# Layer 1 of a two-layer graph network: transposes and all that follows them move one step closer to the sums

## What was changed

In layer 1 the lags of all parts behind agg and h are one smaller: on TensorE the transposes go from 3 to 2 and the products from 5 to 4; on VectorE the eviction hT goes from 4 to 3, the bias sum from 6 to 5 and the results from 7 to 6; on ScalarE aT goes from 4 to 3, squares and norms from 6 to 5 and the store from 8 to 7. The lags of gathers, picks, sums (1), agg (2) and h (2) stay. The order of the parts within a step, the buffers and the instructions themselves stay, and each engine has one step less.

```diff
...
 
 
             def layer1_step(i, u):
-                n = grp(i, u, 6)
+                n = grp(i, u, 5)
                 if n:
                     n, slot, r = n
 
...
                                               rstd1[:, bass.ds(n * T + j, 1)], nb1[:, bass.ds(n * T + j, 1)],
                                               ALU.mult, ALU.add)
                     ins.then_inc(S["o_h2"], 1)
-                n = grp(i, u, 4)
+                n = grp(i, u, 3)
                 if n:
                     n, slot, r = n
 
...
                     need(dve, S["o_mm"], n - 1)
                     V.tensor_scalar(hT[:, slot % 2, :], bank[6 + slot % 2][:, :], 0.0, None,
                                     ALU.max).then_inc(S["o_hT"], 1)
-                n = grp(i, u, 7)
+                n = grp(i, u, 6)
                 if n:
                     n, slot, r = n
 
                     dve.wait_ge(S["o_nrm"], n + 1)
                     V.reciprocal(inv[:, slot, :], nrm[:, slot, :]).then_inc(S["o_inv"], 1)
-                n = grp(i, u, 7)
+                n = grp(i, u, 6)
                 if n:
                     n, slot, r = n
                     dve.wait_ge(S["o_inv"], n + 1)
                     for j in range(T):
                         ins = V.scalar_tensor_tensor(x1[:, slot, j, :], x1[:, slot, j, :],
-                                                     inv[:, slot, j:j + 1], xb[:, eighth(u, 7), j, :],
+                                                     inv[:, slot, j:j + 1], xb[:, eighth(u, 6), j, :],
                                                      ALU.mult, ALU.add)
                     ins.then_inc(S["o_y"], 1)
 
...
             with dve.If(bad_n > 0):
                 general_vector(dve, 1)
             link(V.tensor_copy(bank[3][:, 0:P], iota[:, 0:P]))
-            rounds(dve, layer1_step, 7)
+            rounds(dve, layer1_step, 6)
 
 
         @block.tensor
...
                 m = grp(i, u, 1)
                 if m:
                     third = third_of(m[0])
-                n = grp(i, u, 5)
+                n = grp(i, u, 4)
                 if n:
                     n, slot, r = n
 
...
                                                    (aT[:, slot % 2, :], w1[:, 1, :])], S["o_mm"])
                 if m:
                     place = places(1, m[0])
-                n = grp(i, u, 3)
+                n = grp(i, u, 2)
                 if n:
                     n, slot, r = n
 
...
             pe.wait_ge(S["n_evac"], GROUPS)
             with pe.If(bad_n > 0):
                 general_products(pe, 1)
-            rounds(pe, layer1_step, 6)
+            rounds(pe, layer1_step, 5)
 
 
         @block.scalar
...
                         ins = A(agg[:, slot % 2, j, :], bank[4 + slot % 2][:, j * D:(j + 1) * D], ACT.Copy,
                                 scale=scale_of(2, n, j))
                     ins.then_inc(S["o_agg"], 1)
-                n = grp(i, u, 8)
+                n = grp(i, u, 7)
                 if n:
                     n, slot, r = n
                     act.wait_ge(S["o_y"], n + 1)
...
                 if g and eighth(u, 2 - REACH) == 0:
                     g, slot, r = g
                     repeat_first(S[f"r_in{slot}"], 64 * (r + 1))
-                n = grp(i, u, 6)
+                n = grp(i, u, 5)
                 if n:
                     n, slot, r = n
                     act.wait_ge(S["o_sum"], n + 1)
...
                         ins = A(junk[:, j, :], x1[:, slot, j, :], ACT.Square,
                                 accum_out=ss[:, slot, j:j + 1])
                     ins.then_inc(S["o_sq"], 1)
-                n = grp(i, u, 4)
+                n = grp(i, u, 3)
                 if n:
                     n, slot, r = n
 
                     act.wait_ge(S["o_tp"], n + 1)
                     need(act, S["o_mm"], n - 1)
                     A(aT[:, slot % 2, :], bank[slot % 2][:, :], ACT.Copy).then_inc(S["o_aT"], 1)
-                n = grp(i, u, 6)
+                n = grp(i, u, 5)
                 if n:
                     n, slot, r = n
                     act.wait_ge(S["o_sq"], n + 1)
...
             for k in range(4):
                 act.wait_ge(S[f"x1_out{k}"], 16 * LAPS[k])
                 act.wait_ge(S[f"t1_out{k}"], 16 * LAPS[k])
-            rounds(act, layer1_step, 8)
+            rounds(act, layer1_step, 7)
 
             for k in range(4):
                 act.wait_ge(S[f"y_out{k}"], 16 * LAPS[k])
```

## The computation

```python
h = jnp.maximum(_layernorm(x, axis=-1), 0.0)
x = x + _L1_gnn_ref(h, L1_gnn_weight, L1_gnn_bias, src, dst)
...
    norm = jnp.power(jnp.clip(deg, 1.0, None), -0.5)[:, None]
    fh = h * norm
    agg = jax.ops.segment_sum(fh[src], dst, num_segments=n) * norm
    cat = jnp.concatenate([h, agg], axis=1)
    out = cat @ weight + bias
    nrm = jnp.sqrt(jnp.sum(out * out, axis=1, keepdims=True))
    return out / nrm
```

## Baseline

| What | Value |
|---|---|
| median of 3 runs | 1364.5 us (1361.48 to 1366.86) |
| profiled execution | 1367.3 us, span 1365.5 us |
| 1100 to 1300 us, in layer 1: TensorE matmul busy | 191.51 of 200 us |
| the same: VectorE, ScalarE, GpSimd busy | 168.96, 144.54, 151.82 us |
| the same: granted TensorE clock | 1.00 |

### Its profile

The page is one execution under the profiler, slowest core; times in us unless marked ns, Lnnn a source line. Parts: engine busy times, 40 slices in busy tenths (PEclk is TensorE's granted clock), DMA queues, the critical chain, the costliest instruction groups (busy, mean ns, idle before and its releaser), DMA issues.

```text
span 1365.5 us, 35309 instructions
## 1 busy us (share of the span) xinstructions
PE 1202.1 (88%) x8474; PEld 988.2 (72%) x8474; DVE 1155.4 (85%) x4633; ACT 992.0 (73%) x3437; POOL 1003.3 (73%) x1229
## 2 busy tenths in 40 slices
PE   6895999996999888888989981899999999999997
PEld 3444777774777666666666761899998989998997
DVE  8998888765999989989899985488888888888897
ACT  6883666662788888888888874477777777776776
POOL 4875999986777777777777762777777777777771
PEclk9997999998999999999999996899999999999999
DMA  4003898875999999999999994265555555555653
GB/s 133 1 1 110 275 281 267 269 235 181 290 309 314 315 316 307 320 310 316 309 315 304 309 288 156 54 161 149 164 156 161 157 159 154 162 161 147 161 162 107
DMA packets 267868, 288.27 MB, mean 211 GB/s; under 512 B 27228, under 2 KB 179655, under 8 KB 267659
## 3 DMA queue, kind: packets, MB, share of 16 engines
q1 hardware_dynamic: 148490, 131.12, 32.3%
q10 hardware_dynamic: 94080, 102.99, 21.7%
q0 software_dynamic: 25088, 51.63, 15.4%
HBM read 182.66 MB, written 102.96 MB: 209 GB/s over the span
## 4 chain that ended last, share of the span: by engine, by line
PE 31%; POOL 30%; issue 14%; DVE 11%; DMA 10%; ACT 2%; ACTq 0%; DVEq 0%; SPq 0%; POOLq 0%
POOL gath L621 19%; PE bank L1137 13%; PE bank L1172 11%; DMA gath<-table,src_use 7%; POOL ring L621 6%; POOL h L641 5%; DVE gath L287 4%; DMA ring<-table,src_use 2%; DVE low_hot L281 2%; PE bank L1250 2%; PE bank L1109 2%; PE bank L1252 2%; PE bank L1132 1%; DVE pick L929 1%; DVE v L981 1%
## 5 line engine op out<-in xcount | busy, mean ns | idle before, releaser
L1172 PEld LDWEIGHTS bank<-ring,pick 128*128 128x128 f32 x3344 | 408.6, 197 | 116.6 <-issue 115.4
L621 POOL DMA_INDIRECT ring<-table,src_use x392 | 375.0, 957 | 150.9 <-issue 139.9
L621 POOL DMA_INDIRECT gath<-table,src_use x392 | 379.0, 967 | 129.5 <-issue 111.9
L1172 PE MATMUL bank<-ring,pick 128*128 x3344 | 430.2, 284 | 48.8 <-DMA ring<-table,src_use 27.9
L929 DVE TENSOR_TENSOR pick<-bank,rel 128x512 f32<-128x512 f32 x418 | 267.9, 686 | 112.0 <-PE bank L1172 85.2
L1398 ACT ACTIVATE agg<-bank,scales 128x128 f32<-128x128 f32 x392 | 111.7, 368 | 136.5 <-PE bank L1172 135.8
L641 POOL TENSOR_SCALAR h<-xb,rs,nb 128x128 f32<-128x128 f32 x392 | 178.2, 469 | 24.8 <-DVE nb L857 23.2
L1338 ACT ACTIVATE q<-ya,scales 128x128 f32<-128x128 f32 x392 | 125.3, 390 | 73.9 <-DVE scales L961 65.3
L1370 ACT ACTIVATE h<-x,bi,sc 128x128 f32<-128x128 f32 x392 | 161.4, 494 | 0.6 <-ACT h L1370 0.5
L1137 PE MATMUL bank<-w,hT 128*128 128x128 f32 x784 | 156.9, 282 | 5.0 <-DVE x L1017 3.5
L1201 PE MATMUL bank<-gath,ident 128*128 128x512 f32 x196 | 108.5, 636 | 51.3 <-DMA gath<-table,src_use 51.2
(11 more groups left out here) (135 smaller groups left out, 2071.4 us busy)
## 6 DMA issues: line engine op xcount, KB each, us to landing
xb<-in_x SPq DMA_DIRECT2D x196, 256.0 KB, 4.8
table<-ya ACTq DMA_DIRECT2D x98, 258.0 KB, 4.2
ya<-table SPq DMA_DIRECT2D x98, 258.0 KB, 4.5
edge<-in_edgeT SPq DMA_DIRECT2D x98, 256.0 KB
x_dram<-x ACTq DMA_DIRECT2D x98, 256.0 KB
table<-h ACTq DMA_DIRECT2D x98, 256.0 KB
xb<-x_dram SPq DMA_DIRECT2D x98, 256.0 KB
out<-x ACTq DMA_DIRECT2D x98, 256.0 KB
```

The source lines that it names most:

```text
L621: pool.indirect_dma_start(out=dst, out_offset=None, in_=table, in_offset=bass.IndirectOffsetOnAxis(ap=col, axis=0)).then_inc(landed, 16)
L1172: return mm(sums_out(layer, par, j), pick[:, par, k * T + j, :], ring_flat[:, k * w:][:, bass.ds(place[j], w)], start=k == 0 and j % in_ba ...
```

## Forecast, written ahead of the run

GpSimd's gathers were taken to set layer 1's pace at 5.04 us a step, equalled by the new loop; a loop loss of 2 to 3 us would offset the tail's 2.5 us gain: 1365 us, range 1358 to 1374 us.

## On the chip

The edit hardly moved the run time (+0.26%).

The change made the kernel a little slower: 1366.82 us as the median of 22 runs (1361.99 to 1370.07) against 1362.62 us for the kernel before, also in 22 runs (1359.44 to 1366.86). The ratio is 1.0026, with a 95% interval of 1.0016 to 1.0037, which is 3.5 us (2.2 to 5.0). The two medians are 4.2 us apart.

What follows compares the result with a forecast made beforehand.

Steps and rivals of the forecast that it cites:

- a small loss in the loop: Layer 1's steady steps: expected to lose 2 to 3 us in all, offsetting the gain at the tail.
- The pace before: Layer 1's steady stretch before the change: GpSimd sets the pace, four gathers of 958 ns plus gaps making 5.04 us a step.
- The prediction's own sum for TensorE: TensorE's step in layer 1 before the change: products 1.90, transposes about 0.9 and sums 2.09 us, 4.9 us in all.
- The gap that the profile calls "issue" before the sums: TensorE's 0.40 us idle before each step's sums in layer 1, read as waiting for gathers to land.
- The new loop: Layer 1 after the change: agg and h 1.90, hand-over 0.07, transposes 0.88, sums 2.09 us, about 4.94 us a step.
- The allowance for wide groups: Layer 1's sums: 992 matmuls in 59 steps are 0.8 more than 16 a step, worth 0.1 us.
- VectorE's half of h: Layer 1's loop: if this or the hand-overs stretch it by 0.15 us, 98 steps cost 15 us, giving 1377 us.
- Equal to GpSimd's step, so the gap swallows the wait: Layer 1's new step totals 5.04 us, same as GpSimd's, so the gap before the sums should barely absorb the wait.
- The end, said to give 2.4 to 2.5 us: Tail behind the last gather: one group of products and transposes leaves, 2.8 us, less two new waits of 0.2 us.

## Afterwards

### Why the prediction was right, and by how much its terms were off

The forecast was no change within 0.5%, at 1365 us (1358 to 1374): a shorter end against a small loss in the loop. The measured time is 1366.8 us against 1362.6 us before, slower by 0.26%, or 3.5 us (2.2 to 5.0).

**The main cause.** With the transposes a step closer, each step became one chain: sums, agg, ScalarE's half of h, transposes, next sums. It took 4.87 us in 72 of 97 steps, and more around the 13 "wide" groups, whose tiles need a third pick and a third matmul each: 493.2 us from the first to the last agg instead of 488.3 us. The end behind the last agg shrank from 15.1 to 12.2 us. The sum, 4.9 - 2.9 = 2.0 us, is that of one trace of each kernel. Two further kernels in which the transposes stood as before had 488.0 and 486.3 us of loop and 14.4 and 15.5 us of end; against the mean of all three (487.5 and 15.0 us) the change costs 5.7 us and returns 2.8. The first sum lies just under the interval of the measured 3.5 us (2.2 to 5.0), the second inside it. That the loop is the cause was shown by runs: with h written a step earlier in the changed kernel the loop fell to 486.6 us and the time to 1358.3 us, ratio 0.9967 (0.9950 to 0.9985), while the same edit in the kernel before gave 0.9996 (0.9983 to 1.0008).

**The pace before, said to be GpSimd's: borne out.** From the first to the last of 392 gathers the trace of before has 1337.18 - 843.88 = 493.3 us, 5.05 us for four, and a step from agg to agg took 488.28 / 97 = 5.03 us on average, though undisturbed steps of 4.45 us occur. The prediction's own sum for TensorE, 4.9 us, counts 0.14 us twice: the sums were timed to the first agg, at 1206.45 us, but the products had begun at 1206.31 us. That leaves about 4.75 us, still under the gathers' step. Making ScalarE's part of h 0.37 us longer in the kernel before left the time at 0.9996 (0.9981 to 1.0011), as it must if TensorE and ScalarE have slack. Three more kernels with slack on TensorE, two with the transposes as before and the changed one with h a step earlier, also step at their gathers' pace: 5.03, 5.01 and 5.02 us a step against 5.04, 5.03 and 5.03 us for four gathers. The gap that the profile calls "issue" before the sums was read by the prediction as waiting for the gathered rows to land, and the trace bears that out. Of 23 such gaps in the trace, 20 end 0.19 us after the last landing recorded for the rows that these sums need. After the last gather's instruction ended, at 1338.12 us, its last landing is recorded at 1340.67 us, and the sums that need it began at 1340.86 us. The Trainium skill, page "Perfetto Trace Analysis", section "DMA Instruction — SWDGE (GPSIMD)", says that such an instruction's end in the profile is the end of writing descriptors and not the landing of the data; the trace agrees, with 2.55 us from that end to the last landing.

**The new loop, said to take 4.94 us: right in kind, 0.07 us too long.** The trace of after has 1.91 us from agg to the end of h, 0.05 us to the transposes, 0.93 us to the sums and 1.99 us to the next agg, 4.88 us. When one tile more was put on ScalarE's half of h, each step grew by 0.38 us and the kernel to 1.0246 (1.0223 to 1.0269) of the time before, so this chain does set the step.

**The allowance for wide groups, said to be 0.1 us a step: too small, and this is the term that was off.** It counted their extra matmuls (2.84 instead of 1.95 us, 0.89 us each) as an average. It left out that VectorE makes a third pick for such a group before its half of h, which holds up the transposes by 0.75 instead of 0.21 us. Together these are 0.89 + 0.54 = 1.43 us for each of 13 groups, 18.6 us or 0.19 us a step. 97 x 4.87 + 18.6 = 491.0 us, of the measured 493.2; the first step, at 6.40 us, has most of the rest. The prediction did name VectorE's half of h, as what would make the kernel slower by stretching the loop by 0.15 us; it did so, but in 13 steps alone, by 0.54 us each, which is 0.07 us as a mean of all. A run bears out VectorE's share: in the changed kernel with one tile of h moved from VectorE to ScalarE, VectorE was done in time, the step with the third pick was as long as a plain one (5.25 us), and a wide group cost 0.90 us, that of its matmuls. The loop's error of 0.07 us too long and this one of 0.09 us too short nearly cancelled in the sum, which was luck.

**"Equal to GpSimd's step, so the gap swallows the wait": only in part.** In plain steps 4.87 us is less than the gathers' 5.05 us, so the wait of 0.21 us would cost nothing by itself. But the wide groups crowd at the start and near the end of the layer, and a step of 4.87 us gains back only about 0.2 us. The distance from the start of the last gather of the following group to the start of a group's agg, which shows how far TensorE trails the gathers, rose from 6.4 to 15.6 us in the first 18 groups, fell to 6.6 us by group 77, rose to 11.0 us by group 84 and stood at 8.5 us for group 96, where the kernel before had 5.8 us. So it was the loop, not the gathers, that decided when the layer was over. The loss in the loop that the prediction put at 2 to 3 us, with no sum behind that figure, was 4.9 us in these traces.

**The end, said to give 2.4 to 2.5 us: right.** It gave 2.9 us in the traces of the kernels before and after. One group of products and one of transposes no longer stand behind the last sums. From trace to trace this stretch varies by about 1 us: 14.4 to 15.5 us in three kernels with the transposes as before, 11.5 to 12.6 us in three with them a step closer.

### What to carry to other kernels

Taking a step out of a software pipeline shortens the end once, but it can close a loop that costs in every step. Before doing so, add up everything the consumer will wait for, on each engine, and do it for the longest kind of step and not for the average one. Then move what does not depend on the freshly closed edge out of it: here the changed kernel with h a step earlier kept the shorter end (11.5 us) and lost nothing in the loop (486.6 us), at 0.9967 of the time before.

### What was not expected of the hardware

A third tile of h on ScalarE added 0.37 us to the stretch of h (0.89 to 1.26 us), although one such instruction lasts 504 ns on average: neighbours overlap in the trace, and the row's mean duration overstates what one more costs here. And a loop across two engines, handed over by semaphores, ran at 4.86 to 4.90 us in 72 of 97 steps, while the steps of the kernel paced by gathers spread from 4.45 to 6.57 us, two aside, with nearly the same mean (5.03 against 493.2 / 97 = 5.08 us). And the last landing recorded for a group's rows came 2.18 us after the end of its fourth gather's instruction, as the median of 97 groups of the kernel before (1.50 to 3.12 us): a gather that shows as done is not yet usable.
